# The layout of the one-hot slot tables: eight keys outside, places inside

## The diff under test

The two tables, the values and the two counting tables they are compared with keep their size and content; the axis of the eight keys moves outside that of the places (96) or experts (48). The comparisons read the key with a broadcast along the innermost axis instead of the one before it, and each matmul reads neighbouring elements where it read every eighth.

```diff
@@ -234,10 +234,10 @@
             sb_twice(n, [P, m]) for n, m in (("y_a", ND), ("xb_a", NX), ("xb_b", NX)))
         y_b = sb("y_b", [P, ND])
 
-        hot_low = y_b[:].bitcast(BF16)[:, 0:ST * CAP * TOPK].rearrange("p (j c k) -> p j c k", j=ST, c=CAP)
+        hot_low = y_b[:].bitcast(BF16)[:, 0:ST * CAP * TOPK].rearrange("p (j k c) -> p j k c", j=ST, c=CAP)
         hots = xb_a[:].bitcast(BF16)
-        hot_high = hots[:, 0:ST * NEW * TOPK].rearrange("p (j e k) -> p j e k", j=ST, e=NEW)
-        hot_value = hots[:, ST * NEW * TOPK:3 * ST * NEW * TOPK].rearrange("p (j v e k) -> p j v e k", j=ST, v=2, e=NEW)
+        hot_high = hots[:, 0:ST * NEW * TOPK].rearrange("p (j k e) -> p j k e", j=ST, e=NEW)
+        hot_value = hots[:, ST * NEW * TOPK:3 * ST * NEW * TOPK].rearrange("p (j v k e) -> p j v k e", j=ST, v=2, e=NEW)
         gu0 = [v.rearrange("p (k e o) -> p k e o", k=KC, e=EPG)
                for v in (late[:, 0:NG], late[:, NG:2 * NG], x_flat[:, 0:NG])]
         down0 = [v[0:INTER0].rearrange("p (e d) -> p e d", e=EPG)
@@ -274,8 +274,8 @@
         mask_b = sb("mask_b", [1, BATCH, 1, CTX], BF16)
         k1_blk = sb("k1_blk", [P, KC, 8, CTX])
         tables = k1_blk[:].rearrange("p m h c -> p (m h c)").bitcast(BF16)
-        iota_low = tables[:, 0:CAP * TOPK].rearrange("p (c k) -> p c k", c=CAP)
-        iota_high = tables[:, CAP * TOPK:(CAP + NEW) * TOPK].rearrange("p (e k) -> p e k", e=NEW)
+        iota_low = tables[:, 0:CAP * TOPK].rearrange("p (k c) -> p k c", c=CAP)
+        iota_high = tables[:, CAP * TOPK:(CAP + NEW) * TOPK].rearrange("p (k e) -> p k e", e=NEW)
         great = sb("great", [P, 4, 8])
         den1, rden1 = (sb(n, [P, 4, 8]) for n in ("den1", "rden1"))
         soft = prob[:].rearrange("p j m s -> p j (m s)")
@@ -508,7 +508,7 @@
             pool.memset(selsum[:], 0.0).then_inc(S["place_set"], 1)
             pool.memset(ones_b[:], 1.0).then_inc(S["place_set"], 1)
             for table, n in ((iota_low, CAP), (iota_high, NEW)):
-                pool.iota(table, [[1, n], [0, TOPK]], base=0, channel_multiplier=0,
+                pool.iota(table, [[0, TOPK], [1, n]], base=0, channel_multiplier=0,
                           allow_small_or_imprecise_dtypes=True).then_inc(S["place_set"], 1)
             pool.memset(v_blk[1], 0.0).then_inc(S["vblk_zero"], 1)
             pool.wait_ge(S["cst_in"], 16)
@@ -1059,7 +1059,7 @@
                     at_least(pe, S["value_set"], 3 * b + 3)
                 for k in range(TOPK):
                     first = isinstance(b, int) and (b, j, k) == (0, 0, 0)
-                    mm = pe.matmul(banks[4][0:CAP, 0:2 * NEW], hot_low[:, j, :, k], hot_value[:, j, :, :, k],
+                    mm = pe.matmul(banks[4][0:CAP, 0:2 * NEW], hot_low[:, j, k, :], hot_value[:, j, :, k, :],
                                    start=first, stop=True, skip_group_check=True)
                 if j == ST - 1:
                     mm.then_inc(S["slot_mm"], 1)
@@ -1546,16 +1546,16 @@
             def c_high(b):
 
                 at_least(dve, S["choice_set"], 6 * b + 5)
-                dve.tensor_tensor(hot_high, iota_high[:, None].broadcast_to([P, ST, NEW, TOPK]),
-                                  high_b[:, :, None, :].broadcast_to([P, ST, NEW, TOPK]), ALU.is_equal)\
+                dve.tensor_tensor(hot_high, iota_high[:, None].broadcast_to([P, ST, TOPK, NEW]),
+                                  high_b[:, :, :, None].broadcast_to([P, ST, TOPK, NEW]), ALU.is_equal)\
                     .then_inc(S["hot_set"], 1)
 
             def c_low(b):
 
                 at_least(dve, S["choice_set"], 6 * b + 6)
                 at_least(dve, S["slot_mm"], b)
-                dve.tensor_tensor(hot_low, iota_low[:, None].broadcast_to([P, ST, CAP, TOPK]),
-                                  low_b[:, :, None, :].broadcast_to([P, ST, CAP, TOPK]), ALU.is_equal)\
+                dve.tensor_tensor(hot_low, iota_low[:, None].broadcast_to([P, ST, TOPK, CAP]),
+                                  low_b[:, :, :, None].broadcast_to([P, ST, TOPK, CAP]), ALU.is_equal)\
                     .then_inc(S["hot_set"], 1)
 
             def c_value(b):
```

## The computation

```python
top_v, top_i = jax.lax.top_k(probs, TOP_K)               # TOP_K = 8
top_v = top_v / jnp.sum(top_v, axis=-1, keepdims=True)
sel_new = old_to_new[top_i]
flat_e = sel_new.reshape(-1)
tok = jnp.repeat(jnp.arange(T), TOP_K)
oh = (flat_e[:, None] == jnp.arange(E)[None, :]).astype(jnp.int32)   # E = 48
pos = jnp.sum(jnp.cumsum(oh, axis=0) * oh, axis=-1) - 1
valid = pos < CAP                                        # CAP = 96
pos_c = jnp.where(valid, pos, CAP)
xb = jnp.zeros((E, CAP + 1, H), x.dtype).at[flat_e, pos_c].set(x[tok])
```

## The kernel as it stood

| | |
|---|---|
| median of 3 runs | 632.95 us (632.71 to 639.23) |
| profiled execution | 634.56 us, span 632.7 us |
| mean granted TensorE clock | 0.866 of full speed |
| busy PE / DVE / ACT / POOL | 516.4 / 398.0 / 235.8 / 319.7 us |
| slot matmuls (L1062) | 128 matmuls, 26.3 us busy |
| chain that ended last | PE 51%, DMA 16%, POOL 9%, issue 9%, DVE 7% |

### Its profile

One profiled execution on the slowest core, in us unless ns is written; L12 is line 12 of the kernel. 1 busy time (PEld: TensorE's weight loads), 2 busy tenths in 40 slices (PEclk: granted clock), 3 DMA queues, 4 the chain that ended last, 5 costly groups with the idle time before them and its releaser, 6 DMA issues.

```text
span 632.7 us, 10742 instructions
## 1 busy us (share of the span) xinstructions
PE 516.4 (82%) x3362; PEld 405.1 (64%) x3362; DVE 398.0 (63%) x1187; ACT 235.8 (37%) x493; POOL 319.7 (51%) x387
## 2 busy tenths in 40 slices
PE   4867899999767767667565289999999999999984
PEld 2645676667454756656454034688888888898984
DVE  4456687888864322122124959888888887887663
ACT  1224343444210221111111024566666657574441
POOL 5354255544212577777777548544444443443321
PEclk9988787788855786776677599999999999999999
DMA  6379211100113495667644443000000000000000
GB/s 195 84 221 316 101 38 34 32 26 20 38 37 99 135 233 144 142 171 180 154 71 53 67 124 108 1 2 18 2 18 1 18 2 18 0 18 19 0 18 18
DMA packets 34583, 47.07 MB, mean 74 GB/s; under 512 B 6830, under 2 KB 28342, under 8 KB 34534
## 3 DMA queue, kind: packets, MB, share of 16 engines
q1 hardware_dynamic: 24998, 35.50, 17.7%
q0 software_dynamic: 7680, 10.33, 9.8%
q10 hardware_dynamic: 1856, 0.63, 0.4%
HBM read 32.51 MB, written 13.92 MB: 73 GB/s over the span
## 4 chain that ended last, share of the span: by engine, by line
PE 51%; DMA 16%; POOL 9%; issue 9%; DVE 7%; SPq 5%; ACT 2%; POOLq 0%; DVEq 0%; ACTq 0%
PE bank L95 7%; PE bank L97 6%; PE bank L96 6%; PE bank L1236 5%; DMA x_all<-in_x 4%; DMA sum_scratch<-x_all,give 3%; DMA sum_scratch<-y_b,give 3%; DMA sum_scratch<-y_a,give 3%; PE bank L1166 2%; POOL prob L467 2%; PE bank L1217 2%; PE bank L1251 2%; PE bank L1269 2%; POOL sum_scratch L554 2%; PE bank L1238 2%
## 5 line engine op out<-in xcount | busy, mean ns | idle before, releaser
L613 POOL TENSOR_TENSOR act_low<-act,act_high 128x256 fp32r<-128x256 f32 x64 | 47.1, 737 | 103.1 <-ACT act_high L863 99.0
L95 PE MATMUL bank<-hT,gu_all_cut 128*128 128x256 f32 x256 | 75.0, 293 | 0.4 <-DVE act L1857 0.4
L96 PE MATMUL bank<-hT_low,gu_all_cut 128*128 128x256 f32 x256 | 71.8, 281 | 0.0
L1869 DVE SCALAR_TENSOR_TENSOR delta<-bank,share_c,delta 128x256 f32<-128x256 f32 x112 | 49.0, 479 | 33.9 <-PE bank L97 33.6
L467 POOL TENSOR_SCALAR prob<-prob,hi,lo 128x512 f32<-128x512 f32 x32 | 28.4, 892 | 64.4 <-ACT prob L679 64.4
L97 PE MATMUL bank<-hT,late_cut 128*128 128x256 f32 x192 | 53.7, 280 | 0.0
L95 PEld LDWEIGHTS bank<-hT,gu_all_cut 128*128 128x128 f32 x256 | 48.2, 188 | 1.9 <-issue 1.1
L96 PEld LDWEIGHTS bank<-hT_low,gu_all_cut 128*128 128x128 f32 x256 | 48.2, 188 | 0.2
L1166 PE MATMUL bank<-xbT,late 128*96 128x96 f32 x256 | 39.5, 347 | 7.9 <-DVE xbT L1693 7.2
L1166 PEld LDWEIGHTS bank<-xbT,late 128*96 128x96 f32 x256 | 37.8, 257 | 9.9 <-DVE xbT L1693 4.7
L603 POOL TENSOR_TENSOR prob<-prob,rden 128x512 f32<-128x512 f32 x32 | 33.9, 1064 | 18.4 <-DVE rden L1779 18.4
(11 more groups left out here) (242 smaller groups left out, 1428.0 us busy)
## 6 DMA issues: line engine op xcount, KB each, us to landing
late<-in_gu SPq DMA_DIRECT2D x8, 768.0 KB, 5.2
late<-in_down SPq DMA_DIRECT2D x8, 384.0 KB, 4.8
x_all<-in_gu SPq DMA_DIRECT2D x4, 768.0 KB, 5.1
sum_scratch<-zrow SPq DMA_DIRECT2D x18, 128.0 KB, 2.2
x_all<-in_x SPq DMA_DIRECT2D x8, 256.0 KB, 2.7
gu_all<-in_gu SPq DMA_DIRECT2D x8, 256.0 KB, 8.7
sum_scratch<-x_all SPq DMA_DIRECT2D x8, 256.0 KB, 2.4
rows_scratch<-h_rows SPq DMA_DIRECT2D x8, 256.0 KB, 2.2
```

Of the source, the lines that this page charges most:

```text
L95: pe.matmul(out, left[0].bitcast(F32R), right[0].bitcast(F32R), start=start, stop=False)
L96: pe.matmul(out, left[0].bitcast(F32R), right[1].bitcast(F32R), start=False, stop=False)
L613: pool.tensor_tensor(act1_low[e % 2][:].bitcast(F32R), act1[e % 2][:], act1_high[e % 2][:], ALU.subtract)\
L1869: ins = dve.scalar_tensor_tensor(o_rows[:, j, :], banks[7][:, D * j:D * j + D], share_c[:, j, e:e + 1], before, ALU.mult, ALU.add)
```

## On the chip

Change in run time: +0.50%.

| | before | after |
|---|---|---|
| median of 20 runs | 634.98 us (631.85 to 639.23) | 638.42 us (635.68 to 641.34) |
| ratio after / before | | 1.0050, 95% interval 1.0031 to 1.0070 |
| profiled execution, span | 634.56 us, 632.7 us | 635.68 us, 633.8 us |
| busy PE / DVE | 516.4 / 398.0 us | 498.1 / 403.9 us |

The kernel became half a per cent slower. TensorE's busy time fell by 18.3 us, VectorE's rose by 5.9 us (its two comparisons alone by 9.6), and the end moved with neither sum.

A forecast was written before the change was run, and what follows sets the result against it. No engine is full in layer 0's pipeline; a PE, ACT, POOL and DVE loop sets the pace, slot work ends last in the final iterations. +6.9 - 2.3 = +4.6 us, less one, gave 636.5 us, range 629.5 to 641.

The forecast's parts named there:

- the case that the comparisons keep their pace: Strongest opposite case: VectorE loses nothing with step 0, last two iterations give back 2.3 to 4 us, about 630 us; no separate chance.
- The size of VectorE's loss: Layer 0's two comparisons: with double pace lost, they grow by about 0.39 and 0.78 us, 1.17 us a batch.
- TensorE's gain hides in the steady iterations: Layer 0's steady iterations: PE's slot matmuls hide behind POOL's clipping, so their gain does not show there.
- TensorE's gain in the drain: Last two iterations of layer 0: packed slot matmuls gain about 0.8 and 1.5 us; sixteen fall from 3.13 to about 1.6.
- The steady loss: Five steady iterations of layer 0: longer comparisons less 0.49 us of slack cost about 0.7 us each, 3.4 us.
- VectorE's loss in the drain: Three draining iterations of layer 0: the comparisons' growth costs 1.17 us each, 3.5 us.
- The sum: Layer 0's pipelined stage: VectorE's losses less TensorE's gain, +6.9 - 2.3 = +4.6 us, before one is taken off.
- the one microsecond taken off: Deduction from the +4.6 us of layer 0's stage, for waits that absorb part of it.

## Afterwards

### Why the prediction was right, and where its terms were off

**Main cause.** The kernel is 0.5% slower (634.98 to 638.42 us) because the two VectorE comparisons read the key with step 0 innermost and lose their double pace: 0.95 to 1.75 us over the places, 0.50 to 0.90 us over the experts, on a path that sets the pace of the loop. With the new layout and each key written twice, so that the comparisons read it with step 1 innermost, they took 0.95 and 0.50 us again, and the kernel took 630.77 us against 634.03 before, on the same chip. That is also about what the prediction gave for the case that the comparisons keep their pace (about 630 us). With the old layout and only the keys in f32 they took 1.75 and 0.90 us and the kernel 642.54 us. The Trainium skill, "VectorE: DVE Perf Modes", section "What auto-detection actually checks", states that a two-source operation packs two elements when every tensor is 16-bit with step 1 or -1. The three pairs of durations agree with it on both conditions.

In what follows, the steady part is five iterations of layer 0's pipeline, from the first to the sixth attention product (L1425) after the comparisons have begun, and the drain reaches from there to the first reading of the finished slots (L1661). The steady part took 92.11 us before and 96.91 after, the drain 31.62 and 31.75.

**The size of VectorE's loss: right.** The forecast took 0.78 and 0.39 us from the slopes of bf16 and f32 rows in the old trace. Measured: 0.80 and 0.40 us.

**TensorE's gain hides in the steady iterations: right.** The forecast let the slot matmuls hide behind POOL's clipping there. With packed matmuls and short comparisons the five steady iterations took 92.36 us, before 92.11: the shorter matmuls gave nothing. TensorE's next matmuls (L974) only waited longer for POOL's clipping, in the kernel before and in the one with packed matmuls and pairs of keys:

```profile
140.09 1.08 PE L974 MATMUL bank<-prob,early 128*32 128x256 f32 x8 [0.23 <-POOL prob L467]
```
```profile
140.31 1.08 PE L974 MATMUL bank<-prob,early 128*32 128x256 f32 x8 [1.65 <-POOL prob L467]
```

**TensorE's gain in the drain: right, a little small.** Forecast 0.8 + 1.5 = 2.3 us; measured 2.67 us: the drain took 31.62 us before and 28.95 with packed matmuls and pairs of keys. The last sixteen matmuls went from 3.13 to 1.51 us.

**The steady loss: mechanism right, size too small.** The forecast was 0.7 us in each of five iterations, 3.4 us: the comparisons' growth less 0.49 us of slack, read in one iteration between the end of VectorE's statistics and POOL's turn to them. Measured: 96.91 - 92.11 = 4.80 us. Each iteration can be cut at four events that follow each other: the attention product (L1425), POOL's turn to the statistics (L479), its second clipping (L467, behind the small steps that begin at L479) and the comparison over experts (L1549). The table gives the time added against the kernel before, in us, from the timelines: of the changed kernel by iteration, and the sums of three others (the old layout with keys in f32; the changed kernel with only the comparison over places slow; the changed kernel with all keys in pairs):

| stretch | it. 1 | 2 | 3 | 4 | 5 | sum | f32 keys | only places slow | pairs |
|---|---|---|---|---|---|---|---|---|---|
| product to POOL's turn (the comparison over places lies here) | 0.25 | -0.07 | 0.46 | 0.41 | 0.50 | 1.55 | 1.56 | 1.54 | 0.00 |
| POOL's turn to its second clipping | 0.13 | 0.04 | 0.12 | 0.13 | 0.12 | 0.54 | 0.53 | 0.55 | -0.02 |
| second clipping to the comparison over experts (TensorE's matmuls lie here) | 0.25 | -0.01 | 0.00 | 0.00 | 0.54 | 0.78 | 0.15 | 0.63 | 0.27 |
| comparison over experts to the next product | 0.37 | 0.41 | 0.39 | 0.39 | 0.37 | 1.93 | 1.93 | -0.01 | 0.00 |
| all | 1.00 | 0.37 | 0.97 | 0.93 | 1.53 | 4.80 | 4.17 | 2.71 | 0.25 |

The comparisons cost the first, second and fourth rows, 4.0 us, the same with the keys in f32. The comparison over experts costs its whole 0.40 us, since it stands straight ahead of the attention product. That over places costs 0.80 us less the slack, and the slack is not the same each time: in the kernel before POOL turned to the statistics 0.64, 0.97, 0.43, 0.49 and 0.41 us after their end, of which it needs 0.10 us even when it waits for them (158.37 to 158.47 in the trace after). The second iteration of the kernel before, whose slack covers the whole 0.80 us:

```profile
97.95 0.25 DVE L1438 BATCH_NORM_AGGREGATE mv_d<-stat_d 128x2 f32<-128x6 f32 x2
...
99.17 0.55 POOL L479 TENSOR_SCALAR ve_d<-mv_d,rs 128x2 f32<-128x2 f32 x1
```

The second row was not in the forecast: where POOL comes to wait, its first small step took 0.55 us instead of 0.43. Neither was the third row, which follows TensorE's clock. In the fifth iteration the matmuls for places and weights behind the attention (L1051, L1052 in the windows below) ran at a granted clock of 0.52 instead of 1.00. First the kernel before, then the one after (columns: us, busy PE, PEld, DVE, ACT, POOL, PEclk, DMA share, GB/s):

```profile
162.50:163.20 0.70, 0.70 (x12) 0.70 (x9) 0.00 (x0) 0.55 (x2) 0.00 (x0) 1.00 0.03 10
```
```profile
165.80:167.00 1.20, 1.20 (x12) 1.20 (x9) 0.00 (x0) 0.87 (x2) 0.00 (x0) 0.52 0.50 173
```

The same work took 1.20 us instead of 0.70, so about 0.5 us of the row's 0.54. With the keys in f32 this row moved by +0.66 us in the third iteration and by -0.65 in the fourth: these matmuls ran at 0.50 where the kernel before had 1.00, and at 1.00 where it had 0.50. So this row can move by more than half a microsecond either way from one execution to the next. In the fifth iteration it was +0.54 and +0.56 us in the two kernels with packed matmuls and a slow comparison, and +0.15 in the other two; whether the change itself lowers the clock there is not shown by one trace each.

**VectorE's loss in the drain: too large.** Forecast 1.17 us three times, 3.5 us. The drain came out at +0.13 us with TensorE's 2.67 us given back, so the loss was 2.8 us; with the keys in f32 and TensorE as before it was 34.43 - 31.62 = 2.81 us. Within the drain lie three comparisons over places but only two over experts (the first batch's lies ahead of the steady part): 3 x 0.80 + 2 x 0.40 = 3.2 us. One of the two over experts (0.40 us) costs nothing: VectorE waited 1.10 us for the gate's logits behind it before and 0.70 us after, so the longer comparison fits into the wait. These lines are from the timelines of VectorE, first before, then after:

```profile
180.56 0.56 DVE L1549 TENSOR_TENSOR xb_a<-k_blk,high_b 128x768 bf16<-128x768 bf16 x1
182.21 0.42 DVE L1473 TENSOR_TENSOR logit<-bank,unkept 128x256 f32<-128x256 f32 x1 [1.10 <-PE bank L1022]
```
```profile
185.49 0.96 DVE L1549 TENSOR_TENSOR xb_a<-k_blk,high_b 128x768 bf16<-128x768 bf16 x1
187.14 0.42 DVE L1473 TENSOR_TENSOR logit<-bank,unkept 128x256 f32<-128x256 f32 x1 [0.70 <-PE bank L1022]
```

**The sum.** Forecast +4.6 us for this stage, measured +4.93: two misses of opposite sign, the steady part 1.4 us above the forecast and the drain 1.1 us below. Forecast +3.5 us against the 632.95 us of three runs, measured +3.44 us between the medians of 20 (634.98 and 638.42). That this is so close is in part luck: the one microsecond taken off "for waits that absorb part" was not shown as such. The profiled execution after is the shortest of its 20 (635.68 us), and its span is only 1.1 us above that before (633.8 against 632.7), so in this pair of traces 3.8 us of the 4.93 lie outside the stage. Of these 1.5 us came back right behind it: layer 1's key projection (eight matmuls, L1138) took 4.34 instead of 5.84 us, at a granted clock of 0.82 instead of 0.60. That does not come from packed matmuls alone: with pairs they are packed too, and the projection took 5.61 us. Single executions of one kernel differ by several microseconds, so what the other stages give back can't be read from one trace each.

### What to carry to other kernels

Before an axis is moved outward for one engine's sake, look at what becomes innermost for the others: a broadcast that lands on the innermost axis cost the bf16 comparisons here their double pace (0.95 to 1.75 us), and a key written twice side by side gave it back at no visible cost. A busy time of TensorE that shrinks by 18 us says nothing of the end: price each side by what waits for it, iteration by iteration, read the slack in every iteration and not in one (here 0.41 to 0.97 us), and count it only to where the waiting engine would really start.

### What the runs showed of the hardware that was not expected

The strided slot matmuls did not feel TensorE's clock. The timeline of TensorE in the kernel before, and the windows of two such stretches (columns as above):

```profile
136.47 1.72 PE L1062 MATMUL bank<-xb_a,y_b 128*96 128x96 bf16 x8
...
157.30 1.58 PE L1062 MATMUL bank<-xb_a,y_b 128*96 128x96 bf16 x8
```
```profile
136.40:138.00 1.60, 1.60 (x9) 1.53 (x9) 1.26 (x5) 0.78 (x2) 1.41 (x4) 1.00 0.00 0
157.10:158.90 1.80, 1.78 (x10) 1.54 (x9) 1.77 (x4) 0.00 (x0) 1.80 (x2) 0.50 0.00 0
```

With elements 16 bytes apart eight of them took 1.6 to 1.7 us at a granted clock of 1.00 (2.4 GHz) and of 0.50 (1.2 GHz) alike. Packed, in the kernel after, eight took 0.56 us (0.07 each) at 1.00, and the last sixteen 1.51 us (0.09 each) at 0.50, so these took longer at the lower clock:

```profile
157.97:158.53 0.56, 0.56 (x9) 0.43 (x8) 0.37 (x3) 0.56 (x2) 0.08 (x2) 1.00 0.00 0
201.44:202.95 1.51, 1.51 (x17) 1.51 (x18) 0.00 (x0) 0.00 (x0) 0.00 (x0) 0.50 0.96 328
```

Only the step between the elements differs, so the strided reading, and not the array at its clock, set the 0.2 us each. Whether it was that of the stationary or of the moving operand was not tried. The Trainium skill, "SBUF — State Buffer", section "Door 1: The DMA port swizzle", speaks of 16-byte lines of SBUF and of a penalty for each access that crosses to a new one; that agrees with the direction. It counts 8 bf16 as the stride that is still free; at a step of 8 elements it was not free here.
